# Listing the rows of each expert block with matrix products, and gathering and scattering them with GpSimd inside the blocks

## The diff under test

1. `route` no longer copies rows. `h` is stored once, in order of tokens, to `h_rows` in HBM (four transfers of 512 KB by SyncE); row 0 of it is a row of zeros. The 16 zero fills are gone, one row is filled in their place.
2. The rows of each block are found by products. For each of the 64 columns of choices (16 tiles times 4 choices) VectorE makes a matrix with 128 columns, the place within a block, that holds the pair's number plus one where the place fits and zero elsewhere (`rows_of`, a scalar operation of 128x128 with two operands per row), and one with 80 columns, the block, that holds ones and zeros (`blocks_of`, made eight at a time as 128x640). 64 products on TensorE add up to the number of the pair that stands in each place of each block. `row_lists` turns that into `token_row` (which row of `h_rows` to read) and `out_row` (where to write the result).
3. The space for `rows_of` is the high half of experts 8 to 15, and other tensors of `route` lie in `w2` of experts 10 to 15. So the split of experts 8 to 15 waits until the products are done (`blocks_read`), and 1.5 MB of `w2` are loaded in `route` after the last of `blocks_of`. `wg` is loaded during the second attention.
4. GpSimd makes the low halves of experts 0 to 7 (L1351 of the new kernel), VectorE those of 8 to 15.
5. In `experts_sorted` GpSimd gathers the rows of each block from `h_rows` (three blocks ahead) and scatters the 128 results to `expert_rows`, now in the order of the pairs; SyncE does neither. There are 79 blocks in place of 80. TensorE reads the expert's number once per block, without a check of its range, and keeps it in one of four registers.
6. The results of a token lie side by side now, so the end loads them with six plain transfers (2 MB three times, 1 MB, 512 KB twice) into the space of the low halves, and VectorE adds them tile by tile. The output goes out in six pieces.

The core of the diff:

```diff
-BLOCKS = B * S * TOPK // P + E
+BLOCKS = (B * S * TOPK + E * (P - 1)) // P
@@ route, GpSimd
-            for g in range(GROUPS):
-                wait_alone(pool, slot_done, g + 1, passed)
-                for n in range(U * TOPK * g, U * TOPK * (g + 1)):
-                    nc.gpsimd.indirect_dma_start(out=sorted_rows, out_offset=bass.IndirectOffsetOnAxis(ap=slot[:, n:n + 1], axis=0),
-                                                 in_=h[:, n // TOPK, :], in_offset=None).then_inc(scattered, 16)
-            pool.wait_ge(scattered, 16 * TILES * TOPK)
+            for e in range(E // 2):
+                wait_alone(pool, w_hi_done, e + 1, passed)
+                nc.gpsimd.tensor_tensor(w13[1][:, e], w13[1][:, e].bitcast(F32), w13[0][:, e].bitcast(F32), ALU.subtract)
@@ route, TensorE
+            for c in range(2 * GROUPS):
+                pe.wait_ge(rows_done, c // 2 + 1)
+                pe.wait_ge(blocks_done, c + 1)
+                for n in range(PART):
+                    last = nc.tensor.matmul(ps_found[c // GROUPS], rows_of[:, PART * c + n, :], blocks_of[c % 2][:, n, :],
+                                            start=(c % GROUPS == 0 and n == 0), stop=(c % GROUPS == GROUPS - 1 and n == PART - 1))
+                last.then_inc(blocks_read, 1)
@@ route, ScalarE
+            for g in range(1, GROUPS):
+                copies(g)
+            split_hi(0)
+            split_hi(1)
+            act.wait_ge(shifted_done, 1)
+            nc.scalar.activation(shifted[:], shifted[:], ACT.Exp).then_inc(exped, 1)
+            act.wait_ge(blocks_read, 2 * GROUPS)
+            split_hi(2)
+            split_hi(3)
@@ route, VectorE: place_rows, place_blocks and the order of the parts
+                nc.vector.tensor_tensor(edge[:, mine], rank[:, mine], in_block[:, mine], ALU.subtract)
+                for n in range(CHOICES * g, CHOICES * (g + 1)):
+                    last = nc.vector.tensor_scalar(rows_of[:, n, :], row_number[:], in_block[:, n:n + 1], out_number[:, n:n + 1],
+                                                   ALU.is_equal, ALU.mult)
...
+                for half in range(2):
+                    c = 2 * g + half
+                    part = slice(PART * c, PART * (c + 1))
+                    if c >= 2:
+                        dve.wait_ge(blocks_read, c - 1)
+                    nc.vector.tensor_tensor(blocks_of[half][:], along(edge[:, part], EVEN), across(starts[:], PART), ALU.is_equal)\
+                        .then_inc(blocks_done, 1)
...
+            for g in range(GROUPS):
+                rms_norm(g)
+            dve.wait_ge(made, 9)
+            then(nc.vector.tensor_scalar(behind, behind, 0.0, 1.0, ALU.is_gt, ALU.mult))
+            choose(0)
+            choose(1)
+            place_rows(0)
+            choose(2)
+            place_rows(1)
+            choose(3)
...
+            place_rows(2)
+            lengths()
+            place_rows(3)
+            for g in range(GROUPS):
+                place_blocks(g)
+            experts_of_blocks()
+            row_lists()
+            gate()
+            split_lo(2)
+            split_lo(3)
@@ experts_sorted, GpSimd
+            for s in range(AHEAD):
+                gather(s)
+            for s in range(BLOCKS):
+                if s + AHEAD < BLOCKS:
+                    gather(s + AHEAD)
+                if s < B:
+                    pool.wait_ge(x1_loaded, 16 * (s + 1))
+                    xr = x_res[:, NT * s:NT * s + NT, :].rearrange("p t d -> p (t d)")
+                    nc.gpsimd.tensor_tensor(xr, xr, x1[:], ALU.add).then_inc(x1_added, 1)
+                if s >= 2:
+                    scatter(s - 2)
+            scatter(BLOCKS - 2)
+            scatter(BLOCKS - 1)
@@ experts_sorted, SyncE
+            results = expert_rows[1:CAP * TOPK + 1].rearrange("(t p k) d -> p t (k d)", p=P, k=TOPK)
+            for n, (t0, t1) in enumerate(parts):
+                sp.dma_start(taken[:, t0:t1], results[:, t0:t1]).then_inc(taken_done[n], 16)
```

More of the change, by code:

```diff
@@ L1346, in _ @@
                 last.then_inc(routed, 1)
+                if g:
+                    ranks(g - 1)
+            pe.wait_ge(counted, GROUPS)
+            nc.tensor.matmul(ps_total, ones[:], before[:, TILES, :], start=True, stop=True).then_inc(totalled, 1)
             ranks(GROUPS - 1)
-            nc.tensor.matmul(ps_l[0][:, 256:256 + E], ones[:], before[:, TILES, :], start=True, stop=True).then_inc(totalled, 1)
+            for c in range(2 * GROUPS):
[5 more added lines that the diff above has]
+                last.then_inc(blocks_read, 1)
             pe.wait_ge(laid, 1)
-            for n in range(2):
-                last = nc.tensor.matmul(ps_l[1][0:1, P + P * n:2 * P + P * n], pair[:, n:n + 1], ident[:], start=True, stop=True)
-            last.then_inc(tabled, 1)
+            nc.tensor.matmul(ps_l[1][0:1, P:2 * P], expert[:], ident[:], start=True, stop=True).then_inc(tabled, 1)
         @block.scalar
@@ new lines, in place_rows, with lengths @@
+                last.then_inc(rows_done, 1)
+            def lengths():
+                dve.wait_ge(totalled, 1)
+                then(nc.vector.tensor_copy(counts[:], ps_total))
+                then(nc.vector.tensor_tensor(picked, along(counts[:], E), across(starts[:, 0:E], E), ALU.is_gt))
+                then(nc.vector.tensor_reduce(n_blocks[:], picked, AX_X, ALU.add))
+                then(nc.vector.tensor_tensor(picked, behind, across(n_blocks[:], E), ALU.mult))
+                then(nc.vector.tensor_reduce(skipped[:], picked, AX_X, ALU.add))
@@ L1502, in _, with gate @@
+            def gate():
+                dve.wait_ge(exped, 1)
+                then(nc.vector.tensor_reduce(esum[:], shifted[:], AX_X, ALU.add))
+                then(nc.vector.reciprocal(einv[:], esum[:]))
+                nc.vector.tensor_tensor(gates[:].rearrange("p (t k) -> p t k", k=TOPK), shifted[:],
+                                        einv[:].rearrange("p (t o) -> p t o", o=1).to_broadcast([P, TILES, TOPK]), ALU.mult)
+            dve.wait_ge(made, 3)
             then(nc.vector.memset(before[:, 0, :], 0.0))
-            rms_norm(0)
+            dve.wait_ge(loaded, 16)
@@ L1559, in trips, with blocks_of, is_block @@
             body(TRIPS - 1, TRIPS - 2, (TRIPS - 1) * BODY_E)
+        def blocks_of(last):
+            return range(LAST if last else BODY_E)
+        def is_block(base, c, last):
+            return not last or c < LAST
         @block.sync
         def _(sp):
-            def load(s, row):
-                sp.dma_start(rows[s % BODY_E][:], row_blocks[row]).then_inc(rows_loaded[s % BODY_E], 16)
-            def store(i, c):
-                sp.dma_start(out_blocks[i, c], y[c][:]).then_inc(y_stored[c], 16)
```

375 lines of the change are left out of this document (179 added, 196 removed).

## The program it belongs to

```python
h = _rms(x, ff_ln_w)
logits = h @ wg                                   # 16 experts
topv, topi = jax.lax.top_k(logits, TOP_K)         # TOP_K = 4
gate = jax.nn.softmax(topv, -1)
a = silu(h @ w1[e]) * (h @ w3[e])                 # for each chosen expert e
y = a @ w2[e]
return x + moe                                    # moe: the four y, weighted with gate
```

## The kernel as it stood

| what | us |
|---|---|
| median of the three runs | 2507.9 |
| the profiled execution: its time | 2508.59 |
| the profiled execution: its span | 2506.8 |
| TensorE busy | 2096.3 (84%) |
| VectorE busy | 1485.5 (59%) |
| ScalarE busy | 1259.8 (50%) |
| GpSimd busy | 1026.4 (41%) |

### One profiled run, no edit

The page is one execution under the profiler, slowest core; times in us unless marked ns, Lnnn a source line. Parts: engine busy times, 40 slices in busy tenths (PEclk is TensorE's granted clock), DMA queues, the critical chain, the costliest instruction groups (busy, mean ns, idle before and its releaser), DMA issues. The chain is left out here.

```text
span 2506.8 us, 50009 instructions
## 1 busy us (share of the span) xinstructions
PE 2096.3 (84%) x13222; PEld 1635.0 (65%) x13223; DVE 1485.5 (59%) x4487; ACT 1259.8 (50%) x3705; POOL 1026.4 (41%) x1578
## 2 busy tenths in 40 slices
PE   7769999999999999856799999999999951699950
PEld 5447877777787787645577777777777650466630
DVE  2456666666666666467666666767667654233333
ACT  2336666666666666434466565656565651233310
POOL 0134444444444444355455555555555447200026
PEclk9979999999999999978899999999999975799985
DMA  7169300000000000055300100100100052322224
GB/s 199 49 190 344 121 13 10 0 0 21 2 0 13 10 0 0 32 186 197 108 17 15 33 15 17 31 17 15 33 13 19 32 169 98 101 80 80 81 77 129
DMA packets 126812, 160.79 MB, mean 64 GB/s; under 512 B 14896, under 2 KB 108848, under 8 KB 125744
## 3 DMA queue, kind: packets, MB, share of 16 engines
q1 hardware_dynamic: 120624, 143.50, 18.2%
q0 software_dynamic: 6144, 16.79, 2.1%
HBM read 81.08 MB, written 79.17 MB: 64 GB/s over the span
## 5 line engine op out<-in xcount | busy, mean ns | idle before, releaser
L614 POOL TENSOR_SCALAR la_probs<-la_probs,la_inverse 128x512 f32<-128x512 f32 (+3 forms) x512 | 263.5, 535 | 371.5 <-DVE la_inverse L910 371.5
L614 POOL TENSOR_SCALAR ga_probs<-ga_probs,ga_inverse 128x512 f32<-128x512 f32 (+3 forms) x512 | 263.5, 535 | 250.5 <-DVE ga_inverse L910 248.3
L902 DVE CUSTOM_DVE_ANT_0 la_probs<-la_ps_s,mask 128x512 f32<-128x512 f32 (+3 forms) x512 | 240.6, 489 | 201.7 <-PE la_ps_s L676 189.5
L805 ACT ACTIVATE ga_probs<-ga_probs,ga_neg_max 128x512 f32<-128x512 f32 (+3 forms) x512 | 284.5, 556 | 123.6 <-DVE ga_neg_max L902 123.5
L902 DVE CUSTOM_DVE_ANT_0 ga_probs<-ga_ps_s,mask 128x512 f32<-128x512 f32 (+3 forms) x512 | 235.4, 486 | 164.3 <-PE ga_ps_s L676 163.4
L805 ACT ACTIVATE la_probs<-la_probs,la_neg_max 128x512 f32<-128x512 f32 (+3 forms) x512 | 285.7, 558 | 69.3 <-DVE la_neg_max L902 69.1
L676 PE MATMUL la_ps_s<-la_keys,la_qt_hi 128*128 128x512 f32 (+3 forms) x1024 | 259.8, 341 | 8.5 <-DMA la_keys<-scratch_lk 4.3
L601 POOL TENSOR_TENSOR ga_q_tok<-ga_rot_a,ga_rot_b 128x512 f32<-128x512 f32 x128 | 163.8, 1280 | 151.3 <-DVE ga_rot_b L885 151.3
L691 PE MATMUL ga_ps_t<-ident,ga_probs 128*128 128x128 f32 x1280 | 208.0, 277 | 1.9 <-ACT ga_probs_t L814 0.9
L676 PE MATMUL ga_ps_s<-ga_keys,ga_qt_hi 128*128 128x512 f32 (+3 forms) x512 | 181.9, 368 | 31.0 <-DVE ga_neg_max L902 16.2
L691 PE MATMUL la_ps_t<-ident,la_probs 128*128 128x128 f32 x1280 | 202.1, 273 | 1.8 <-POOL la_probs L614 0.8
(11 more groups left out here) (284 smaller groups left out, 5360.0 us busy)
## 6 DMA issues: line engine op xcount, KB each, us to landing
scratch_sorted_rows<-mask SPq DMA_DIRECT2D x16, 2048.0 KB, 17.1
ex_rows<-scratch_sorted_rows SPq DMA_DIRECT2D x80, 128.0 KB, 2.0
scratch_expert_rows<-ex_y SPq DMA_DIRECT2D x80, 128.0 KB, 1.7
ga_keys<-scratch_fk SPq DMA_DIRECT2D x34, 256.0 KB, 2.6
scratch_fk<-w SPq DMA_DIRECT2D x8, 1024.0 KB, 4.8
w_lo<-in_L_ffn_w SPq DMA_DIRECT2D x8, 1024.0 KB, 11.9
ga_q_src<-scratch_fq SPq DMA_DIRECT2D x5, 1024.0 KB, 4.7
ga_values<-scratch_fv SPq DMA_DIRECT2D x34, 128.0 KB, 2.0
```

Source lines behind the costliest of these rows:

```text
L614: last = nc.gpsimd.tensor_scalar(pr, pr, inverse[k % P_RING][:, c:c + 1], 1.0, ALU.mult, ALU.mult)
L805: last = nc.scalar.activation(pr, pr, ACT.Exp, scale=-1.0, bias=neg_max[k % P_RING][:, q:q + 1], accum_out=total[k % P_RING][:, SUM_COL[q] ...
L902: nc.vector.tensor_tensor_reduce(out=probs[k % P_RING][:, P_OFF[q]:P_OFF[q] + nk], in0=ps_s[(3 * k + n) % 2][:, col:col + nk], in1=mask[:, ...
```

## Timing with the edit

The edit saved 3.4% of the run time.

The changed kernel takes **2422.0 us** (median of 4 runs, 2420.2 to 2423.6) beside 2508.1 for the kernel before on the same chip: ratio 0.9656, 95% interval 0.9639 to 0.9672. 86 us are gone; forecast were 92, 2416 us. The profiled execution took 2420.2 us, its span 2418.4.

A forecast was written before the change was run, and what follows sets the result against it. The outer stretches were taken as bound by issue of indirect DMAs, the expert blocks by TensorE. Span 2506.8 less 17.7 (`route`), 27.2 (blocks) and 47.1 (end) gave 2414.8, hence 2416 us; range 2392 to 2442.

The forecast's parts named there:

- the likeliest case: Whole kernel: the forecast itself, 2416 us, given a chance of 0.45.
- from the last turn on: End of the expert blocks: 12.1 us before, a scatter landing perhaps 0.3 later, so 12.4.
- zero fills: They hide behind the attention; taking them away gives 0, at most 2 us.
- The lock: `route`: GpSimd's eight subtractions block VectorE operations with SBUF inputs; VectorE loses 15 of 19 us, between 0 and 19.
- The products: `route`, `place_blocks`: 29 of 64 TensorE products at 0.24 us, 35 at VectorE's pace; 14 us, between 11 and 17.5.
- The pace of the blocks: Expert blocks: one register load and fewer steps give 2.92 us per block, between 2.85 and 3.29; 207.3 for 71.
- The slow start: Expert blocks: GpSimd's early additions and loads delay gathers; the eighth block's rows land 30.3 us after the start.
- The end: End: after 8.4 us of first load, VectorE's 64 additions at 0.44 us set the pace; 39.9 against 87.0.
- a free lock: `route`, rival: VectorE's operations slip in between GpSimd's, so the lock costs nothing; 2401 us, chance 0.2.
- the old pace: Expert blocks, rival: the pace stays, issue idle having another cause or GpSimd's DMAs setting it; 2442 us, chance 0.2.
- Loads that bind the end: End, rival: loads and output come below 346 GB/s; at 200 they take 52 us, 2429 in all, chance 0.1.
- GpSimd's issue as a bound: Expert blocks, rival: indirect DMAs issue slowly beside VectorE, 4.4 us per block; 2523 us, slower than before, chance 0.03.

The follow-up runs named there:

- e1: Changed kernel without GpSimd's eight subtractions in `route` (low halves of experts 0 to 7 left out, weights wrong, only time read): 2407.9 us.
- e2: Changed kernel with all sixteen low halves on VectorE at the end of `route`, none on GpSimd: 2417.1 us.
- e6: Changed kernel with 12 unused matmuls of 512 columns on TensorE ahead of the 64 products, to raise the clock: 2421.2 us.
- e3: Changed kernel with TensorE's registers loaded as in the kernel before, two loads per block, each with its own register steps: 2441.0 us.
- e9: Changed kernel with a second, used register load per block on TensorE, without the bounds steps of the old form: 2426.1 us.
- e4: Changed kernel with GpSimd's four additions of x1 at blocks 8, 20, 32 and 44 in place of 0 to 3: 2417.8 us.
- e5: Changed kernel with the first load of results at the end (four tiles, 2 MB) cut into parts of one, one and two tiles: 2423.7 us.
- e7: Changed kernel with a third indirect DMA on GpSimd per block from the ninth on, an extra gather that nothing reads: 2480.4 us.
- e11: Changed kernel, all low halves on VectorE (three between products), x1 additions later, smaller first result loads, first three blocks' gathers in `route`: 2401.9 us.

## Review

### Why the prediction held, and where it missed

The changed kernel behaved as the likeliest case had it, with one term of 2 us or more missed in `route`, one in the blocks and one at the end. Step by step, forecast against measured (us):

| step | forecast | measured |
|---|---|---|
| `choose(0)` starts | 2043.7 | 2043.9 |
| `choose`, `place_rows`, each | 3.6, 5.9 | 3.6, 5.7 |
| `place_blocks`, 64 products | 14 | 16.0 |
| lists and gates; 8 low halves | 2.6; 9.3 | 2.6; 9.2 |
| cost of GpSimd's halves to VectorE | 15 | 14.2 (e1) |
| start of the blocks | 2124.9 | 2125.7 |
| to the eighth turn | 30.3 | 31.3 |
| 71 blocks | 207.3 (2.92) | 211.7 (2.98) |
| from the last turn on | 12.4 | 13.4 |
| the end | 39.9 | 36.3 |
| zero fills | 0 | 0 |

The span adds up to 2414.8 forecast and 2418.4 measured: 0.8 in `route`, 1.0, 4.4 and 1.0 in the blocks, 3.6 back at the end. The median lies 2.5 us further off, since the profiled execution was the fastest of four where I had taken it to be 0.7 above the median. That the sum came so near is in part luck. In `route` the 2 us missed at the products were mostly made up by `place_rows` (0.2 less, four times) and the lock (0.8 less), and the 3.6 back at the end hide most of the 4.4 missed in the pace.

- **The lock** is shown, by e1 for its size and by e2 for what it is worth. I had sized it with the share of operations that would be blocked, four fifths of 19 us; the rows show the mechanism more strictly. Size does not matter: 16 columns cost as much as 256. Not only operations with two inputs in SBUF were hit: a CAST and a TENSOR_SCALAR with one took 1.35 and 2.26 us in place of 0.17, while the reductions, with one input too, kept their 0.59 and 0.42. The Trainium skill (SBUF — State Buffer, "Who interferes with whom") has `cast` and `tensor_scalar` take the shared ports in their two-port modes and `tensor_reduce` never contend on this chip; the rows agree, though they don't show the mode.
- **The products** were the step that failed in `route`: "I let 29 products go at 0.24 and 35 at VectorE's pace". The clock did not rise, all 64 went at 0.21, and TensorE set the pace to the end. I had carried over the rise seen at the start of the expert blocks to another kind of matmul. In e6, where wide matmuls had raised the clock, it fell while these products ran, behind 1.11 us of idle time, and 48 of them in a row didn't raise it again. Since each was faster than the 0.24 that I took for half clock, the miss was 2 us and not 3.
- **The pace of the blocks**: the cause that was named, the loads of registers and the steps beside them, is shown by e3 (19 us); e9 shows that it is the time on TensorE's queue beyond 0.30 to 0.38 us of slack per block, and that a second load alone would have cost 3. The size was missed because I took one gap of 2.92 for every block: the term of 207.3 us measured 211.7. The loop has one of 3.17 in four, and in the earlier trace rows only two turns of a trip stood.
- **The slow start** stayed as forecast, with the four waits for `ex_rows`; e4 shows that the additions on GpSimd, with the waits for their loads, are its cause. It was 1.0 us longer than forecast, and so was the tail; no run was made on these two.
- **The end**: the mechanism held (VectorE back to back behind one long wait for the first load), both sizes were a little high: 0.41 in place of 0.44 for an addition, 2.1 in place of 3.3 us after the last one. The last store has one tile now, where the old one had four; that this is the reason was not tested.
- **The rivals**: a free lock is ruled out by e1, the old pace by the turns 2.98 us apart, and e3 shows what that pace hangs on. Loads that bind the end came up in e5, once VectorE started early, at 404 GB/s and not at 200. GpSimd's issue as a bound is real, e7 reaches it with a third DMA; in the changed kernel a gather or scatter in the blocks took 0.96 to 0.99 us (medians), beside VectorE operations that all read PSUM.

What stays open: whether the 16 operations of L1502 would be hit, since they ran before GpSimd had begun or after it was done; why the products don't raise the clock, and whether they would hold it without idle time ahead of them; and the 3 us of the pace that e3 doesn't explain. A form of the products with fewer and wider matmuls was not tried.

### What to carry to other kernels

Before work is handed from VectorE to GpSimd, list which operations of VectorE lie beside it: one with two inputs in SBUF, and a cast or `tensor_scalar` with one, waited for the end of the GpSimd instruction beside it here, however small it was, so an offload beside many small steps can cost more than it takes over. Issue of indirect DMAs by GpSimd at 1.27 us each is hidden as long as their number times 1.27 stays below the pace of the busiest engine, and additions put at the front of such a queue are better placed where rows have been gathered ahead. When a pace is read from a loop, take the whole trip, not its best gap, and count register loads and checks on the queue against its slack.

### What the runs showed of the hardware

- VectorE operations of 16 columns took 2.1 us each (8.47 for four) beside GpSimd's `tensor_tensor` of 1024 columns, against 0.2 alone; GpSimd kept its 2.33.
- 64 products, back to back for 13.9 us, left the granted clock at 0.50; after other matmuls had raised it to 1.00, and 1.11 us of idle time, it fell back to 0.50 during them and stayed there while 48 ran for 10.43 us (e6).
- The loads of results at the end ran at 414 GB/s on the mean from 2387 to 2396, ahead of the first store of the output, above the 346 of the zero fills.
- A load of a register took 0.30 us on TensorE's queue, the fused steps of its bounds 0.15 and the assertion 0.02; 0.30 to 0.38 us of such extra work per block of 2.98 was hidden.
- Beside low halves on VectorE the issue of a gather took 1.70 to 2.17 us (e11), as that of the scatter in the earlier trace rows: the wait goes both ways.
